# Rotary embedding of a decoder layer: the sine product on VectorE from PSUM, the sum on GpSimd, and two probability-value products at other places

**Trace summary.** One profiled execution on the slowest core, in us unless ns is written; L12 is line 12 of the kernel. 1 busy time (PEld: TensorE's weight loads), 2 busy tenths in 40 slices (PEclk: granted clock), 3 DMA queues, 4 the chain that ended last, 5 costly groups with the idle time before them and its releaser, 6 DMA issues.

```text
span 816.2 us, 14413 instructions
## 1 busy us (share of the span) xinstructions
PE 724.2 (89%) x4404; PEld 556.7 (68%) x4405; DVE 527.7 (65%) x1349; ACT 301.9 (37%) x599; POOL 226.9 (28%) x280
## 2 busy tenths in 40 slices
PE   4768989899988999889987756999999999999994
PEld 3635756677665767557754544888888888888883
DVE  3776877677767777676787552465656656656663
ACT  3324554424644346444466512222222222222220
POOL 0503433436235342543332240011111211111111
PEclk9859999999999999999999986899999999999998
DMA  8567443304532143412446310010010110111010
GB/s 242 154 177 210 130 131 78 78 2 130 157 100 53 24 130 87 142 43 63 120 131 216 103 61 17 14 37 25 26 39 26 39 39 26 39 31 33 30 34 3
DMA packets 41333, 65.70 MB, mean 80 GB/s; under 512 B 11207, under 2 KB 13255, under 8 KB 41296
## 3 DMA queue, kind: packets, MB, share of 16 engines
q1 hardware_dynamic: 36768, 56.85, 26.0%
q0 software_dynamic: 2800, 8.43, 2.8%
q10 hardware_dynamic: 1728, 0.01, 0.1%
HBM read 26.43 MB, written 14.46 MB: 50 GB/s over the span
## 4 chain that ended last, share of the span: by engine, by line
PE 77%; DVE 10%; issue 5%; ACT 2%; POOL 2%; DMA 2%; DVEq 0%; POOLq 0%; SPq 0%; ACTq 0%
PE A L451 11%; PE A L452 11%; PE A L453 11%; PE num L556 5%; PE B L521 5%; PE B L670 4%; PE den L556 4%; PE C L543 4%; DVE B L1067 2%; PE num L451 2%; PE num L453 2%; PE num L452 2%; PE C L453 2%; PE C L451 2%; PE C L452 2%
## 5 line engine op out<-in xcount | busy, mean ns | idle before, releaser
L451 PE MATMUL A<-arena 128*128 128x512 f32 (+2 forms) x472 | 178.9, 379 | 6.2 <-DVE arena L1293 2.9
L452 PE MATMUL A<-arena 128*128 128x512 f32 (+2 forms) x472 | 173.9, 368 | 0.0
L453 PE MATMUL A<-arena 128*128 128x512 f32 (+2 forms) x472 | 173.2, 367 | 0.0
L1067 DVE CUSTOM_DVE_ANT_0 B<-B,cst 128x128 f32<-128x128 f32 (+3 forms) x256 | 122.1, 509 | 52.6 <-PE B L521 50.4
L451 PEld LDWEIGHTS A<-arena 128*128 128x128 f32 x472 | 91.2, 193 | 25.8 <-issue 7.9
L1293 DVE TENSOR_TENSOR arena<-B,arena 128x512 fp32r<-128x512 f32 x77 | 53.0, 688 | 80.1 <-ACT arena L874 80.1
L788 ACT ACTIVATE probsA<-C 128x512 f32<-128x512 f32 (+1 forms) x128 | 62.2, 492 | 109.9 <-PE C L543 109.8
L521 PE MATMUL B<-arena 96*128 96x256 f32 (+2 forms) x256 | 80.3, 360 | 24.0 <-DVE mx L1067 21.8
L453 PEld LDWEIGHTS A<-arena 128*128 128x128 f32 x472 | 91.0, 193 | 14.8
L452 PEld LDWEIGHTS A<-arena 128*128 128x128 f32 x472 | 91.3, 193 | 11.9
L925 POOL TENSOR_TENSOR rope<-rope,cst 128x512 f32<-128x512 f32 x64 | 88.4, 1412 | 25.0 <-DVE rope L1046 25.0
(11 more groups left out here) (153 smaller groups left out, 1291.6 us busy)
## 6 DMA issues: line engine op xcount, KB each, us to landing
arena<-rope SPq DMA_DIRECT2D x192, 128.0 KB, 2.4
probsB<-sorted_rows SPq DMA_DIRECT2D x20, 256.5 KB, 2.7
sorted_rows<-ybuf SPq DMA_DIRECT2D x20, 256.0 KB, 4.0
x_in<-in_x_dram SPq DMA_DIRECT2D x4, 1024.0 KB, 6.6
rows<-in_x_dram SPq DMA_DIRECT2D x4, 1024.0 KB, 6.9
x_in<-in_ctx_dram SPq DMA_DIRECT2D x2, 1024.0 KB, 8.1
rope<-in_ctx_dram SPq DMA_DIRECT2D x2, 1024.0 KB, 7.6
probsA<-in_L_attn_w_qkv_dram SPq DMA_DIRECT2D x2, 768.0 KB, 8.2
```

What stands on the lines that cost most here:

```text
L451: pe.matmul(o, l_hi, r_hi, start=first, stop=False)
L452: pe.matmul(o, l_hi, r_lo, start=False, stop=False)
L453: return pe.matmul(o, l_lo, r_hi, start=False, stop=last)
L1067: a = dve.tensor_tensor_reduce(scores, scores, mask[:, S - w:S], 1.0, -3.0e38, ALU.add, ALU.max, mx[:, qt, h:h + 1])
```

**Starting point.**

- median of 3 runs: 817.18 us (815.89 to 820.55)
- the profiled execution's own time, its span: 817.9 us, 816.2 us
- TensorE matmul, busy: 724.2 us (89%)
- VectorE, busy: 527.7 us (65%)
- ScalarE, busy: 301.9 us (37%)
- GpSimd, busy: 226.9 us (28%)
- chain that ended last: PE 77%, DVE 10%, issue 5%, ACT 2%, POOL 2%, DMA 2%
- granted clock of TensorE, mean: 0.957

**Task.**

```python
qkv = x @ w_qkv + b_qkv                      # 16 heads, head width 32
q, k, v = jnp.split(qkv_by_head, 3, axis=-1)
cos, sin = (sin_cach, cos_cach)              # the names are swapped
q = q * cos + rotate_half(q) * sin
k = k * cos + rotate_half(k) * sin
logits = jnp.einsum('bhqd,bhkd->bhqk', q, k) / math.sqrt(hd)
score = jax.nn.softmax(jnp.where(causal, logits, -9e15), axis=-1)
attn = jnp.einsum('bhqk,bhkd->bhqd', score, v)
x = _layernorm(x + attn @ w_o + b_o)
# then, each with a layer norm: the expert layer, the gated feed-forward layer
```

**Modification.** The sine product of the rotary embedding moves from GpSimd to VectorE, which reads the projection from bank A (with the bias) once more and writes it over part 0; the addition moves from VectorE to GpSimd. Bank A of a q or k projection is now handed back by VectorE. The rounding copy (ScalarE) goes from units 7 and 11 to 9 and 12, the low parts (VectorE) from 8 and 12 to 12 and 14. `weighted` of kt 1 goes from unit 9 to 10, that of kt 2 from unit 13 to the place between the auxiliary transposes and the last half of v. Ahead of the loop VectorE waits for the tables after its first weight splits and takes the same steps.

```diff
         def copied_by_act(uses):
-            return sum(uses.count(c) for c in "qkv")
+            return uses.count("v")
...
                 for u in range(J + 1):
                     if u == J and more >= 1:
                         aux_transposes(s + 1, g + 1)
+                    if u == J:
+                        weighted(s, g, 2)
                     if more >= 2 and u in PROJECT_UNIT[g]:
...
-                    if u in (5, 9, 13):
-                        weighted(s, g, (u - 5) // 4)
+                    if u in (5, 10):
+                        weighted(s, g, u // 5 - 1)
...
-                act.activation(rope[:, g % 2, c, 0, :], bankA_of(use)[:], ACT.Identity, bias=bqkv[:, g % G, c:c + 1]).then_inc(a_copied, 1)
+                act.activation(rope[:, g % 2, c, 0, :], bankA_of(use)[:], ACT.Identity, bias=bqkv[:, g % G, c:c + 1]).then_inc(rope_in, 1)
...
-                        if u in (7, 11):
-                            stack_hi(s + 2, g, u // 11)
+                        if u in (9, 12):
+                            stack_hi(s + 2, g, u // 12)
...
-            def turned(s, g, c):
-
+            def turned(s, g, c, use):
+
+                a, b = rope[:, g % 2, c, 0, :], rope[:, g % 2, c, 1, :]
                 pool.wait_ge(rope_swap, 2 * s + c + 1)
-                for part, table in ((1, cos_t), (0, sin_t)):
-                    a = rope[:, g % 2, c, part, :]
-                    pool.tensor_tensor(a, a, table, ALU.mult).then_inc(rope_mul, 1)
+                pool.tensor_tensor(b, b, cos_t, ALU.mult).then_inc(rope_cos, 1)
+                pool.wait_ge(a_read, read_by_dve(use))
+                pool.wait_ge(rope_cos, 2 * s + c + 1)
+                pool.tensor_tensor(a, a, b, ALU.add).then_inc(rope_sum, 1)
...
-            def rotated(s, g, c):
-
-                dve.wait_ge(rope_mul, 4 * s + 2 * c + 2)
-                a = rope[:, g % 2, c, 0, :]
-                dve.tensor_tensor(a, a, rope[:, g % 2, c, 1, :], ALU.add).then_inc(rope_sum, 1)
+            def turned_sin(s, g, c, use):
+
+                dve.wait_ge(rope_swap, 2 * s + c + 1)
+                dve.scalar_tensor_tensor(rope[:, g % 2, c, 0, :], bankA_of(use)[:], bqkv[:, g % G, c:c + 1], sin_t,
+                                         ALU.add, ALU.mult).then_inc(a_read, 1)
...
                     if more >= 2 and u in (3, 5):
-                        n_act = 6 if g == 0 else ACT_LOOP + ACT_BATCH * b + 3 * (g - 1)
-                        swapped(n_act + u // 5, g, u // 5)
+                        swapped(s + 2, g + 2, u // 5)
+                    if more >= 2 and u in (4, 6):
+                        turned_sin(s + 2, g + 2, u // 6, step_qkv(b, g, u // 6))
...
-                        if u in (5, 9):
-                            rotated(s + 2, g, u // 9)
-                        if u in (8, 12):
-                            rotated_lo(s + 2, g, u // 12)
+                        if u in (12, 14):
+                            rotated_lo(s + 2, g, u // 14)
...
+            dve.wait_ge(tables_loaded, 16)
             for c in range(2):
-                swapped(c, 0, c)
+                swapped(0, 0, c)
+                turned_sin(0, 0, c, (None, TT + c))
```

More of the change, by code:

```diff
@@ L221, in decoder_layer @@
         a_done, a_read, a_copied, xT_hi_ready = sem("a_done"), sem("a_read"), sem("a_copied"), sem("xT_hi_ready")
-        rope_swap, rope_mul, rope_sum = sem("rope_swap"), sem("rope_mul"), sem("rope_sum")
+        rope_in, rope_swap = sem("rope_in"), sem("rope_swap")
+        rope_cos, rope_sum = sem("rope_cos"), sem("rope_sum")
         rope_hi, rope_lo = sem("rope_hi"), sem("rope_lo")
@@ L270, in copied_by_act, with read_by_dve @@
         def copied_by_act(uses):
-            return sum(uses.count(c) for c in "qkv")
+            return uses.count("v")
+        def read_by_dve(use):
+            b, i = use
+            if b is None:
+                return i + 1 - copied_by_act(A_FIRST[:i + 1])
+            return DVE_LOOP + DVE_BATCH * b + i + 1 - copied_by_act(A_STEPS[:i + 1])
         A_LOOP, A_BATCH = len(A_FIRST), len(A_STEPS)
@@ L472, in bank_free @@
                     both = False
-                if both or older[-1] in "qkv":
+                if both or older[-1] == "v":
                     pe.wait_ge(a_copied, acts)
-                if both or older[-1] not in "qkv":
+                if both or older[-1] != "v":
                     pe.wait_ge(a_read, dves)
@@ L595, in run_step @@
                         if g == 2 and u == 0:
-                            pe.wait_ge(a_read, DVE_LOOP + DVE_BATCH * b + TT)
+                            pe.wait_ge(a_read, DVE_LOOP + DVE_BATCH * b + 2 + TT)
                         if c < 2:
@@ L710, in d_part @@
                 times(d_bank[:], hT_hi, hT_lo, lambda k: (down_hi[:, k, :], down_lo[:, k, :])).then_inc(d_done, 1)
-            pe.wait_ge(a_read, DVE_LOOP + DVE_BATCH * (NB - 1) + (E + 1) * KT + TT)
+            pe.wait_ge(a_read, DVE_LOOP + DVE_BATCH * (NB - 1) + 2 + (E + 1) * KT + TT)
             pe.wait_ge(prep_lo, KT)
@@ L976, in run_step @@
                 if more >= 2:
-                    turned(s + 2, g, 0)
-                    turned(s + 2, g, 1)
+                    turned(s + 2, g, 0, step_qkv(b, g, 0))
+                    turned(s + 2, g, 1, step_qkv(b, g, 1))
                 diagonal(s, 1)
@@ L997, in _ @@
                 for c in range(2):
-                    turned(s, s, c)
+                    turned(s, s, c, (None, TT + 4 * s + c))
             run_step(0, 0)
@@ L1041, in x_lo, with swapped @@
                                   xT_hi[:, :, cols].bitcast(F32), ALU.subtract).then_inc(a_read, 1)
-            def swapped(n_act, g, c):
-                hold(dve, dve_passed, a_copied, n_act + 1)
+            def swapped(s, g, c):
+                hold(dve, dve_passed, rope_in, 2 * s + c + 1)
                 dve.stream_shuffle(rope[:, g % 2, c, 1, :], rope[:, g % 2, c, 0, :], SWAP).then_inc(rope_swap, 1)
-            def rotated(s, g, c):
-                dve.wait_ge(rope_mul, 4 * s + 2 * c + 2)
-                a = rope[:, g % 2, c, 0, :]
-                dve.tensor_tensor(a, a, rope[:, g % 2, c, 1, :], ALU.add).then_inc(rope_sum, 1)
+            def turned_sin(s, g, c, use):
+                dve.wait_ge(rope_swap, 2 * s + c + 1)
+                dve.scalar_tensor_tensor(rope[:, g % 2, c, 0, :], bankA_of(use)[:], bqkv[:, g % G, c:c + 1], sin_t,
+                                         ALU.add, ALU.mult).then_inc(a_read, 1)
             def rotated_lo(s, g, c):
@@ L1108, in out_reads @@
                 last = isinstance(b, int) and b == NB - 1
-                return DVE_LOOP + DVE_BATCH * b + ((E + 1) * KT if last else DVE_BATCH - TT)
+                return DVE_LOOP + DVE_BATCH * b + (2 + (E + 1) * KT if last else DVE_BATCH - TT)
             def moments(b):
@@ L1240, in _ @@
             for c in range(2):
-                rotated(0, 0, c)
-            for c in range(2):
                 rotated_lo(0, 0, c)
             for c in range(2):
-                swapped(4 + c, 1, c)
+                swapped(1, 1, c)
+                turned_sin(1, 1, c, (None, TT + 4 + c))
             sort_counts()
@@ L1249, in _ @@
                     w_part_lo(3 * g + c, g, c)
-            for c in range(2):
-                rotated(1, 1, c)
             for c in range(2):
```

**Estimate beforehand.** TensorE, nearly always busy in the attention steps, was the bound, so only its waits could be won: 8.5 us (maxima) and 4 us (masks), less 3.6 and 2 us given back, net 7 of 817.2: 810.2 us, range 803.5 to 817.5.

**After the run.** Run time went up by 1.0%.

The changed kernel takes 826.58 us (median of 14 runs, 822.82 to 831.9), the kernel before 817.6 us in the same comparison: ratio 1.0104, 95% interval 1.0075 to 1.0132. The forecast was 810.2 us and a likely gain; it got slower by 9.0 us.

What follows compares the result with a forecast made beforehand.

Steps and rivals of the forecast that it cites:

- The maxima waits of TensorE fall by two thirds, 8.5 us from 110 us on.: Attention steps: TensorE's waits for VectorE's row maxima, 12.8 us from 110 us on, lose about two thirds, 8.5 us.
- The price of 0.75 us in the prediction: VectorE in an attention step: each sine product takes about 0.75 us; two replace 2.4 us of additions, 0.9 us less.
- Half the mask waits go, 4 us.: Attention steps: half of TensorE's 5.0 and 3.0 us of waits for GpSimd's causal masks go, 4 us.
- Without kt 2 at unit 13 TensorE waits some 2 us more for exponentials or negated maxima.: End of a step: TensorE comes sooner to the auxiliary transposes and waits, giving back some 2 us.
- Bank A comes free later, so the output projection waits: 3.6 us.: Output projection at units 5 and 7 waits some 0.6 us for bank A, three batches twice: 3.6 us given back.
- The way to the other side that was named: Late second low part and stack copies delay the next step's first score 1 us or more in most steps: 824 us.
- the second half of the idea: End of the step: the product of kt 2 fills the time in which the last mask is awaited.

**Why the prediction was wrong.**

The main cause of the measured slowdown (826.58 us against 817.6) is that the probability-value product of key tile kt 2 now stands behind the auxiliary transposes. These need VectorE's negated maxima and so can't start earlier: in a step with an output projection they begin 3.64 us behind the last score part, before as after. Ahead of the transposes the product of about 1.0 us filled a part of that time; behind them it adds to the step. Moved alone in the old kernel it cost 834.16 - 817.8 = 16.4 us. Put back alone at unit 13 of the changed kernel it gave 7.8 us back (818.82 us), and put just ahead of the transposes, still at the end of the step, 11.7 us (814.89 us).

Point by point:

- *The maxima waits of TensorE fall by two thirds, 8.5 us from 110 us on.* There they fell by 9.3 us (12.8 to 3.5), over the whole span by 12.1 us (21.8 to 9.7), with the named cause: the sine product from PSUM took 0.755 us at most, where the addition with both inputs in SBUF took up to 1.772 us beside GpSimd. (The price of 0.75 us in the prediction was read from an operation with both operands in SBUF, `rden` and `arena`, and not one in PSUM; the sine product's median of 0.747 us bears it out even so.) That mechanism was right, the size nearly. Counting it as time was a second step that failed. With the rotary part alone the kernel took 821.53 us, 0.45% more than before: the mask of kt 1 still stood behind four GpSimd operations, its distance from the mask of kt 0 stayed (5.91 us against 5.99), and TensorE waited 12.0 us less for maxima but 10.0 us more for masks. That accounts for the missing gain. The loss of 3.7 us is explained only in part: 1.3 us by bank A (below), and in the profiled execution 2.6 us by more time at half clock (an estimate, made as below). With that mask ahead of k's rotary operations, the same rotary part took 807.06 us, a gain of 1.2%.
- *Half the mask waits go, 4 us.* With both products moved they fell from 8.0 to 3.4 us in the same stretch, 4.6 us, and from 9.5 to 3.8 us over the whole span. Part of it was kt 1's later unit: with kt 2 at unit 13 the kernel took 821.53 us with kt 1 at unit 9 and 818.82 us with kt 1 at unit 10.
- *Without kt 2 at unit 13 TensorE waits some 2 us more for exponentials or negated maxima.* This is the step that failed most, and turned a gain into a loss. The prediction named the wait and sized it at about 0.13 us a step. It was 12.3 us for the negated maxima alone over the span (1.8 to 14.1), at 13 places of 0.5 to 1.4 us, and 3.0 us more for exponentials (3.6 to 6.6). The size could be read in the timeline before: the product took about 1.0 us between the last score part for the maxima and the transposes, the transposes had only 0.25 us of idle before them, and VectorE's run to the negations ended (396.81 + 0.17 = 396.98 us) just ahead of their start at 397.11. With nothing to spare on VectorE's side, removing 1.0 us of work from TensorE there can't bring them forward.
- *Bank A comes free later, so the output projection waits: 3.6 us.* The three steps with an output projection show it clean. From one ScalarE copy of the auxiliary rows to the next it is 397.81 - 366.08 = 31.73 us before and 401.97 - 369.82 = 32.15 us with the rotary part alone, 0.42 us a step or 1.3 us for three batches. All of it arises at one place: TensorE runs level in both kernels up to the first matmul of the output projection, which now waits for the sine product (its second matmul starts 10.75 us into the step before and 11.17 us with the rotary part alone). The second projection bank, counted in too, costs nothing. The term was mis-sized by a factor of nearly three. The same distance is 32.14 us with kt 2 put back and 33.37 us in the changed kernel, 1.23 us for the move of kt 2.
- *The way to the other side that was named:* the DMA copies into the score stacks landing late, 824 us. The time came near by luck, the reason was not it. Waits of score matmuls for those copies are 0.6 us in all.

The waits of the changed kernel and of the one with kt 2 put back at unit 13 account for their difference. Negated maxima 14.1 against 2.0, exponentials ahead of the next score tile 3.5 us against none, one late bank A release 2.2 against 0.5, and masks 3.8 against 14.5: net 12.1 + 3.5 + 1.7 - 10.7 = 6.6 us, for spans of 824.6 and 818.9. So the second half of the idea, filling the wait for the last mask, worked too. It was only smaller than what it cost. Against the kernel before no such sum works: all waits of TensorE listed for its matmuls add up to 80.2 us before and 80.3 us in the changed kernel, whose span is 8.4 us longer. There TensorE's busy time is longer, 731.7 us against 724.2 for the same 4404 matmuls. What the waits gained for maxima and masks didn't come back as time, and only a part of that is the clock's; the rest stays open.

The clock isn't the main cause. The two kernels that differ only in the side of the transposes differ by 1.2 us even in steps at full clock in both (33.37 against 32.15 us, 24.53 against 23.36 us). An estimate of what half clock costs in an execution is the length of each of the 15 attention steps times one minus its granted clock, added up; it takes TensorE for the bottleneck all along. That gives 5.9 us before and 8.0 us in the changed kernel, 2 of the 10 us by which its attention steps are longer. In the old kernel with kt 2 alone moved it gives 14.6 us. So by this estimate about half of the 16.4 us that this run lost is the clock's. Whether the move of the product brought those stretches on isn't shown.

**What to carry to other kernels.**

Before moving work out of a place on the busiest engine, look at the next wait behind that place: if its releaser finishes just when the busy engine arrives, the work is covering latency, and it must stay ahead of the wait (swapping two calls was worth 11.7 us here). When a wait is to be removed, look for the next one in the same stretch, in particular masks or other short jobs that stand behind long work on a slow engine (here a mask of 0.64 us behind four GpSimd operations of 1.26 to 1.28 us: 821.53 us, and 807.06 us with it between them). In both cases the test is the distance between two fixed points of a step, before and after and at the same granted clock, not the total of a row of waits.

**What the runs showed of the hardware.**

The granted clock goes to half (0.50) for short stretches inside the attention steps, 3.4 us of it in the step of batch 2 below, and that step took 24.90 us against 23.35 us in batch 0. Windows of the step of the third head group (us, busy time of PE, PEld, DVE, ACT and POOL, granted clock, DMA share, GB/s), first in the kernel before, for batch 0 and batch 2:

```profile
107.51:130.86 23.35, 20.06 (x138) 13.44 (x139) 17.50 (x48) 11.05 (x23) 9.56 (x10) 1.00 0.45 117
317.40:342.30 24.90, 21.65 (x138) 13.73 (x139) 17.57 (x48) 11.05 (x23) 9.58 (x10) 0.93 0.52 150
```

its stretch at half clock and the one behind it

```profile
333.00:336.40 3.40, 3.40 (x18) 0.83 (x18) 3.29 (x6) 0.27 (x1) 1.53 (x2) 0.50 0.00 0
336.40:340.00 3.60, 3.18 (x28) 2.69 (x28) 1.84 (x7) 1.62 (x5) 0.64 (x1) 1.00 0.00 0
```

and with the rotary part alone and the mask between, for batch 2:

```profile
310.10:332.70 22.60, 20.32 (x139) 13.38 (x140) 16.43 (x49) 11.10 (x24) 9.34 (x10) 1.00 0.56 163
```

So of the 2.3 us between the two steps of batch 2 about 1.5 us go with the clock (24.90 against 23.35 us in the same kernel) and about 0.8 us with the change. With the rotary part alone and the mask behind, this step took 23.8 us at full clock in batch 1; the mask's place is worth 1.2 us of it. The kernel before had this low stretch in batches 1 and 2, the one with the mask between in neither. By the estimate from steps and their granted clocks, half clock cost 5.9 us in the kernel before and 1.3 us in that one. So of the 9.3 us by which its attention steps are shorter in all about half, 4.6 us, are the clock's. That may be why its gain of 10.2 us was above its range.

What brings the low stretch on is open. In batch 2 of the kernel before TensorE waited 1.56 us for a maximum until 332.30 us, and the clock was at half from 333.0 to 336.4 us. But in batch 0 it waited 1.57 us at the same place of the step (until 122.46 us), and the clock stayed at 1.00.

The addition took GpSimd 1.28 us in the kernel after (median) and VectorE 0.68 to 0.69 us in the kernel before with GpSimd idle, so the exchange was fair only because 12 of VectorE's 24 additions ran beside GpSimd's multiplications, at 1.74 to 1.77 us each.
